# Filler products, a moved value projection and routing in pieces, in an eight-core attention and expert layer

## What was changed

It has four parts. Fillers: `keep_busy` calls between the products of the bias, before each of the first two score products of head 1, and behind five steps of head 0; the opening run of fillers goes from 13 to 11, the two in the tail from 15 to 20 and from 1 to 2. Values: the second half of the values is projected behind the picks of head 0, and VectorE adds the value bias ahead of the maxima, with a third transpose of x put ahead of the second projection. ScalarE exponentiates both halves of head 1's bias table ahead of head 0's first shift copy. Routing: the router's products follow the second half, and what follows from them on VectorE and ScalarE is done in pieces behind halves 1, 2 and 3; the adding of the experts' outputs starts at half 5, with two of them.

```diff
-VALUES_AT = 1
-IDLE, IDLE2, IDLE3 = 13, 15, 1
+IDLE, IDLE2, IDLE3, IDLE_MAX = 11, 20, 2, 4
+IDLE_AT = range(3, 8)
+FIRST_ADD = 5
+ADD_BEHIND = 4
+def adds_at(m):
+    due = m - ADD_BEHIND
+    return [] if m < FIRST_ADD else list(range(due + 1)) if m == FIRST_ADD else [due]
+        idle_loop_ps = ps[:, 7, 2 * P:3 * P]
...
 # ScalarE
+                make_etab(1, 0)
+                make_etab(1, 1)
                 copy_shift(0)
-                make_etab(1, 0)
...
-                    if k == EXP_AT[1] and u + 1 < HEADS:
+                    if k == EXP_AT[1] and 1 <= u < HEADS - 1:
                         make_etab(u + 1, 1)
...
-                    if m == 0:
+                    if m == 2:
                         act.wait_ge(top_ready, 1)
                         nc.scalar.activation(sig[:, :, :], top[:, :, 0:2], ACT.Sigmoid).then_inc(sig_ready, 1)
...
 # VectorE
                 nc.vector.tensor_copy(kst[0][0:SHIFT_AT_ROW, 0:512], pick_k_ps[0]).then_inc(picked, 1)
+                dve.wait_ge(v_cleared, 2)
+                dve.wait_ge(rows_loaded, 16)
+                values(0)
...
                 for a in range(QT, QT + AHEAD):
                     take_max(a)
+                values(1)
...
-                    if g == VALUES_AT:
-                        dve.wait_ge(v_cleared, 2)
-                        dve.wait_ge(rows_loaded, 16)
-                        values(0)
-                        values(1)
...
-                for m in range(2 * EXPERTS + DOWN_BEHIND + 1):
+                for m in range(2 * EXPERTS + ADD_BEHIND):
...
-                    if m == 0:
-                        route()
                     if m == 1:
+                        take_logits()
+                    if m == 2:
+                        index_experts()
+                    if m == 3:
                         choose()
-                    if m >= DOWN_BEHIND + 1:
-                        add_expert((m - DOWN_BEHIND - 1) // 2, (m - DOWN_BEHIND - 1) % 2)
+                    for i in adds_at(m):
+                        add_expert(i // 2, i % 2)
...
 # TensorE
                 nc.tensor.transpose(bmax_ps, bmax[:, :], ident[0:HEADS * RQ, 0:HEADS * RQ]).then_inc(bmax_in_ps, 1)
+                keep_busy(3, idle_ps)
                 pe.wait_ge(head_max_ready, 1)
...
+                keep_busy(3, idle_ps)
                 transpose_x(0)
+                keep_busy(1, idle_ps)
                 pe.wait_ge(small_loaded, 16)
                 project(0)
                 transpose_x(1)
+                transpose_x(2)
                 project(1)
-                transpose_x(2)
                 project(2)
...
                 pick_rows(0, pick_k_ps[1], KEYS[1], plane_ready[KEYS[1]])
+                project_values(1)
...
-                    if g == 0:
-                        pe.wait_ge(v_ready, 2)
...
                         pick_rows(1, next_k_ps[1], KEYS[1], plane_ready[KEYS[1]])
-                        project_values(1)
-                for a in range(QT, QT + AHEAD):
-                    score_max(a)
+                pe.wait_ge(picked, 6)
+                keep_busy(IDLE_MAX, idle_ps)
+                score_max(QT)
+                keep_busy(IDLE_MAX // 2, idle_ps)
+                score_max(QT + 1)
...
+                        if g in IDLE_AT:
+                            pe.wait_ge(v_ready, 2)
+                            keep_busy(2, idle_loop_ps)
...
-                    if m == 0:
+                    if m == 1:
                         router()
```

More of the change, by code:

```diff
@@ L761, in _, with take_logits @@
                     nc.vector.tensor_tensor(yt_low[:, half], yt_ps[i], yt_high[:, half], ALU.subtract).then_inc(yt_low_ready, 1)
-                def route():
+                def take_logits():
                     dve.wait_ge(logits_in_ps, 1)
@@ L770, in route, with index_experts @@
                     last.then_inc(top_ready, 1)
+                def index_experts():
                     dve.wait_ge(top_ready, 1)
```

## What the kernel has to compute

```python
x = x + attn(layernorm(x))     # x: (4, 1024, 128) fp32, 16 heads of 8, bias[h, t, s] from a small MLP of t - s
x = x + ffn(layernorm(x))
# attn: softmax(q @ k.T / sqrt(8) + bias) @ v, then @ w_out + b_out
# ffn:  top_k(xt @ router_w.T, 2); gates = sigmoid(top) / sum
#       out += gate_e * ((silu(xt @ w_gate[e]) * (xt @ w_up[e])) @ w_down[e])     for 8 experts, hidden 256
```

## The kernel as it stood

| what | before |
|---|---|
| time, median of 3 runs | 218.37 us (217.33 to 219.25) |
| the profiled execution: time, and span of the slowest core | 218.43 us, 216.6 us |
| spans of the eight cores | 208.4 to 216.6 us |
| TensorE busy | 194.4 us (90%) |
| VectorE busy | 176.5 us (81%) |
| ScalarE, GpSimd busy | 130.0 us (60%), 135.6 us (63%) |
| chain that ended last | TensorE 55%, ScalarE 16%, GpSimd 10%, VectorE 7% |

### One profiled run, no edit

How to read it: one execution, slowest core, us unless ns; L and a number is a source line. 1 busy time by engine, 2 the same in 40 slices (tenths; PEclk the granted TensorE clock), 3 DMA queues, 4 the chain that set the end, 5 groups by cost and what they waited for, 6 DMA issues and landing times.

```text
span 216.6 us, 4858 instructions; the slowest of 8 cores (208.4 to 216.6 us)
## 1 busy us (share of the span) xinstructions
PE 194.4 (90%) x1748; PEld 114.1 (53%) x1748; DVE 176.5 (81%) x371; ACT 130.0 (60%) x239; POOL 135.6 (63%) x156
## 2 busy tenths in 40 slices
PE   6677997999999999999999999996999898999993
PEld 6443552244454444435444443542458786888983
DVE  6872768996999999999799999998272658788885
ACT  2114555676899798898998998996553122322320
POOL 8540402786989989999899999999505276300000
PEclk9955797556999999999999999999557999999999
DMA  6408334426368748828852454600000000000001
GB/s 141 121 18 224 125 149 149 144 72 197 85 201 248 213 160 271 242 78 277 223 185 88 154 149 148 143 6 0 3 0 3 0 0 0 3 0 2 0 3 48
DMA packets 8258, 23.15 MB, mean 107 GB/s; under 512 B 1034, under 2 KB 2618, under 8 KB 8234
## 3 DMA queue, kind: packets, MB, share of 16 engines
q1 hardware_dynamic: 8090, 22.60, 35.9%
q10 hardware_dynamic: 144, 0.23, 0.5%
HBM read 21.29 MB, written 1.54 MB: 105 GB/s over the span
## 4 chain that ended last, share of the span: by engine, by line
PE 55%; ACT 16%; POOL 10%; issue 9%; DVE 7%; ACTq 0%; POOLq 0%; DVEq 0%
ACT prob L548 10%; PE ps L910 9%; PE ps L932 9%; POOL prob L427 7%; PE ps L892 7%; PE ps L1052 6%; PE ps L1039 3%; PE ps L831 3%; PE ps L1041 3%; PE ps L1040 3%; PE ps L853 3%; ACT tables L521 3%; PE ps L940 2%; PE ps L847 2%; PE ps L825 1%
## 5 line engine op out<-in xcount | busy, mean ns | idle before, releaser
L427 POOL TENSOR_TENSOR prob<-prob,tables 128x512 f32<-128x512 f32 x68 | 99.5, 1487 | 10.3 <-ACT prob L548 9.8
L673 DVE CUSTOM_DVE_ANT_0 ps<-ps,tables 128x1024 f32<-128x1024 f32 x64 | 77.6, 1233 | 8.4 <-PE ps L892 7.1
L548 ACT ACTIVATE prob<-ps 128x512 f32<-128x512 f32 x128 | 73.2, 601 | 17.5 <-PE ps L910 8.7
L910 PE MATMUL ps<-qst,kst 98*128 98x512 bf16 x128 | 53.5, 430 | 4.1 <-ACT prob L548 1.7
L699 DVE TENSOR_TENSOR prob<-prob,tables 128x512 f32<-128x512 f32 x53 | 44.8, 852 | 5.9 <-ACT prob L548 5.9
L892 PE MATMUL ps<-kst,qst 72*128 72x512 bf16 x128 | 41.3, 408 | 1.7 <-DVE row_max L673 1.0
L932 PE MATMUL ps<-prob,vall 128*32 128x128 f32 x1024 | 39.1, 299 | 0.0
L932 PEld LDWEIGHTS ps<-prob,vall 128*32 128x32 f32 x1024 | 29.0, 119 | 13.5 <-POOL prob L427 6.1
L910 PEld LDWEIGHTS ps<-qst,kst 98*128 98x128 bf16 x128 | 12.5, 100 | 37.0 <-ACT prob L548 23.0
L521 ACT ACTIVATE tables<-tables 128x704 f32<-128x704 f32 x32 | 24.9, 782 | 0.0
L572 ACT ACTIVATE prob<-ps 128x512 f32<-128x512 f32 x16 | 9.6, 598 | 24.5 <-PE ps L1041 22.8
(11 more groups left out here) (133 smaller groups left out, 201.0 us busy)
## 6 DMA issues: line engine op xcount, KB each, us to landing
tables<-bias_rows SPq DMA_DIRECT2D x16, 704.0 KB, 5.8
kst<-k_planes SPq DMA_DIRECT2D x14, 144.0 KB
rest<-bias_rows SPq DMA_DIRECT2D x7, 256.0 KB, 5.4
w_raw<-w_gate SPq DMA_DIRECT2D x2, 512.0 KB, 6.0
w_raw<-w_up SPq DMA_DIRECT2D x2, 512.0 KB, 6.6
w_raw<-w_down SPq DMA_DIRECT2D x2, 512.0 KB, 7.1
qst<-q_planes SPq DMA_DIRECT2D x42, 24.0 KB
k_planes<-kp SPq DMA_DIRECT2D x1, 768.0 KB, 3.5
```

The source lines that it names most:

```text
L427: pool.tensor_tensor(prob[g % PROBS][:, :], prob[g % PROBS][:, :], etab[u % ETABS][:, k * P:k * P + QUERIES], ALU.mult).then_inc(pool_mult ...
L548: nc.scalar.activation(prob[g % PROBS][:, :], exp_ps[turn_of(g) % 2], ACT.Exp).then_inc(exp_done, 1)
L673: nc.vector.tensor_tensor_reduce(out=max_ps[a % 2], in0=max_ps[a % 2], in1=tab[u % 2][:, q * P:q * P + SEQ], scale=1.0, scalar=-3.0e38, op ...
L910: last = nc.tensor.matmul(exp_ps[turn_of(g) % 2], kst[u % 4][0:KROWS, k * P:(k + 1) * P], qst[u % 4][0:KROWS, :], start=True, stop=by(g) ! ...
```

## Expected

TensorE at its lower clock was taken to bound the preparations and head 0, all engines being nearly full in the bulk of the heads. Terms summed to about minus 6 us, 1 us taken back: 213.0 us, range 208.5 to 218.0.

## Timing with the edit

New time over old: 0.966, so faster.

The changed kernel takes 210.73 us (median of 4 runs, 210.1 to 211.75) against 218.34 us before (217.33 to 219.25): a ratio of 0.966, 95% interval 0.958 to 0.973. The profiled execution took 211.16 us; its slowest core is core 3 with a span of 209.4 us, and the eight cores lie between 202.6 and 209.4 us (208.4 to 216.6 us before). The ratios leave out runs in which one die ran longer at a lower granted clock and runs over 1.5% above the fastest of their kernel; in five of the six runs without the fillers of the preparations cores 6 and 7 ran low for nearly the whole span (a mean granted clock of 0.846 or 0.847, the other six 0.951 to 0.992), so that kernel has no ratio here and its stages are read from cores 0 to 5.

The account below looks back on a forecast made before the run.

Parts of the forecast that it names:

- Preparations: Projections, transposes and value products before head 0: 4.8 of 9.7 us would go at full clock, half counted, minus 2.5 us.
- A value addition in VectorE's wait before its first maximum: Behind the first picks: VectorE's 1.39 us wait has room for one, with the projection moved into a TensorE gap, minus 0.6 us.
- Head 0, where VectorE was to become the bound: In head 0 at the full clock VectorE bounds; of its waits there 2 us are counted as gained.
- The feared cost of fillers on a full TensorE at the low clock: Head 0's clock still falls; ten loop fillers add about 4.5 us, giving 221 us; slower by over 1%: chance 0.10.
- The 0.45 us of the forecast: Head 0's loop: assumed time of each filler at the low clock, from the opening's 13 taking 5.86 us.
- Routing in pieces: Between first and second hidden half: index search and neighbours leave the way, router's products fill the gap, minus 1.3 us.
- Longer tail fillers: In the tail: the longer filler runs cost up to 0.2 us.
- Slowest of eight: Whole kernel: the metric is the slowest of eight cores, each with its own low stretches, so 1 us is taken back.

## Looking back

### Why the prediction held, and which of its steps did not

Forecast were 213.0 us (208.5 to 218.0) and a gain; measured were 210.73 us and 0.966. That TensorE bounds the opening and head 0 because of its lower clock is shown by the runs: the projection that took 2.08 us at 0.50 takes 1.14 us at 1.00, the stage around it fell from 15.7 to 10.9 us, and in head 0 on core 7, from 40 to 45 us at 0.50 before and at 1.00 after, TensorE's busy time fell from 5.00 to 4.74 us and VectorE's rose from 4.72 to 5.00. What lifted the clock in the opening was not chiefly the fillers, and the slowest core came to wait for a transfer that no term names. The sum came close partly by luck, because terms too small and a wait that was not foreseen partly cancel. (The terms give minus 6.2 us, and 213.2 us with 1 us taken back.)

- **Main cause.** The granted clock is 1.00 where it was about 0.5. On six of eight cores it is 1.00 from 12 to 25 us (0.51 before on the slowest), and on six through head 0. From the first transpose of x to the first score product the cores now take 10.9 us instead of 15.7, and from there to head 2's first shift about 3.5 us less in the median. With all new fillers left out the rest of the change alone gave a ratio of 0.978 to before, against 0.966 for the whole; the mean span of a core is 212.7 us before, 208.3 without the new fillers and 204.9 with them. Better filled waits ahead of TensorE's full stretches are what most of the time came from, by moved work in the opening and by fillers in head 0, where the moved work alone changed nothing (17.1 against 17.2 us).
- **Preparations, counted as minus 2.5 us: the step that failed in size and in cause.** From the first transpose to the first score product the cores gained 4.8 us. The prediction put it all on the fillers and gave the moved third transpose nothing. With that one transpose moved in the old kernel, and nothing else, the stage took 12.8 us, which is 2.9 of the 4.8; leaving the stage's seven fillers out of the new kernel cost 1.5 us. The transpose fills gaps of 0.68 us in which TensorE waited for ScalarE's evictions, and the clock from 15 to 20 us rose from 0.50 on seven of eight cores to 0.62 to 0.97: a real product in the gap did what the fillers were meant for.
- **A value addition in VectorE's wait before its first maximum, minus 0.6 us.** 0.2 us: the wait fell by 0.58 us, but from the first score product to the first exponential's scores it takes 7.5 us instead of 7.7.
- **Head 0, where VectorE was to become the bound, minus 2 us.** From the first exponential's scores to head 2's shift transposes, that is too little on cores that wait for nothing (17.2 to about 13.0 us, with VectorE full), and the wrong way on the slowest core (18.6 us). Without the ten fillers of the loop this took 16.2 us in the median, with the clock near 0.74 on six of eight cores; with them 13.9 us. The feared cost of fillers on a full TensorE at the low clock did come on the slowest core: behind its wait for head 2's keys four pairs of them stand on its chain for 3.05 us, the first three at 0.85 or 0.86 us, 0.43 us a filler. The 0.45 us of the forecast were read in the opening, where the granted clock stands at 1.00 (core 7 before, 2 to 8 us), so that the opening's fillers ran at the low clock is not shown. Against leaving them out that core still lost little: without them two cores with waits of 2.8 and 3.2 us took 17.5 and 18.0 us.
- **Not foreseen: the key planes' store.** Coming five microseconds sooner, it met the end of the second bias table's load and took 7.8 us on the slowest core (3.5 to 3.9 us on every core before), which waited 3.63 us for head 2's keys, then ran at a low clock. With head 2's query loads issued while the store ran, the time was 207.65 us. So about 3 us of what the clock gave back was lost to transfers that had been hidden (210.73 less 207.65; the intervals of the two ratios to before overlap). Why the store itself took so long was not tested.
- **Routing in pieces, minus 1.3 us.** The experts' stage fell from 44.2 to 43.3 us, 0.8 us, and without the new fillers six of eight cores took 43.3 us as well.
- **Longer tail fillers, a cost of up to 0.2 us.** They cost nothing measurable (6.9 us before and after up to the second transposes) and removed a low clock at the entry to the experts: two of eight cores took 47.2 and 47.1 us there before, at 0.64 to 0.68 from 170 to 180 us, none more than 43.4 after. With the old number of tail fillers in the new kernel four of eight took 44.9 us, so these fillers are shown to spare 1.6 us of such a core, not all of it. In the time of the whole kernel that alone did not show (210.83 us).
- **Slowest of eight, 1 us taken back.** The mean span of a core fell by 7.8 us (212.7 to 204.9), the time by 7.6. The allowance was not needed. The last head, where the change does nothing, stays uneven (9.3 to 11.7 us over the cores, 9.3 to 13.9 before; medians 10.6 and 10.4); the slowest core before and the slowest after differ there by 3.2 us, which no experiment here puts down to the change.

### What to carry to other kernels

Where TensorE is full at the lower granted clock, look first for real work that can move into its waits ahead of that stretch: here one transpose moved gave more in its stage (2.9 us) than seven fillers (1.5 us). Fillers placed behind a wait that may be long stand on the chain at the low clock once it has fallen (3.05 us here, behind a wait of 3.63 us). Price a stage sped up at what the next bound there allows, and read in the queue's issues which transfers now start earlier and beside what. Where a time is the slowest of several cores, tabulate the stages of all cores: the core that ends last was held up at one place before and at another after.

### What was unexpected of the hardware

Eight cores running the same instructions fell to the lower clock at different places: in the kernel before, cores 1 and 4 at the experts' entry (0.64 to 0.68 from 170 to 180 us; 47.2 and 47.1 us for the stage), cores 0, 2 and 7 in the last head (0.50 from 155 to 160 us; 12.7 to 13.9 us against 9.3). Four of these five spans agree within 0.3 us all the same (216.3 to 216.6 us). Ahead of the last head's shift transposes TensorE waits 1.63 or 1.64 us on every one of the eight; from 150 to 160 us the clock is low on cores 0, 2, 6 and 7 (0.55 to 0.66) and 1.00 on cores 1, 3, 4 and 5, so that wait alone does not settle it. One core differs from run to run as well: over seven runs of the kernel before the mean granted clock of core 1 lies between 0.904 and 0.958.

A store of 768 KB took 3.5 us on core 7 before, where the DMA engines had stood idle (a busy share of 0.01 from 22.6 to 25.2 us), and 4.1 to 7.8 us on the eight cores after the change, 7.8 where it met the end of a table load that itself took 9.6 us.
